# Seven slots of gathered rows, an in-place transposed one-hot, and an earlier order of loads and stores in a graph network kernel

## The edit

- `pre` has seven slots (`RING`) instead of four. A step's slot is `(4 * k + j) % 7`, which closes on itself since a loop body is 7 groups of 4 steps, and a gather waits for the softplus of seven steps before. `logs` has two slots instead of four, with the exponentials waiting for the message of two steps before; the d stores are staged in the two slots of `logs` and in `msg`.
- The destinations are loaded into `lhs`, and the transposed one-hot overwrites them there. `dst_b` is gone. The load of the destinations waits for the product of four steps before, as that of the edge features does; it waited for the one-hot alone.
- SyncE begins the ends and edge features of the first group before the s stores, and its destinations and table entries after the first eight of these. The d stores follow the s stores directly. GpSimd starts the stores of the group table and of the destinations in layer 1, which SyncE did, and clears `sums` after that. The edge weights and biases come through ScalarE's queue, and the node weights in three parts.
- Layer 1 makes its plan (`planned`) after 13 of the 25 double windows of the s table, not after all. The batch norm's square root and scale come after ScalarE's copies. Layer 2's residual additions into `x_t` go from the loop over the d table into the first 25 steps, one in each.

```diff
@@ buffers
-        dst_b = sb("dst_b", [P, SLOTS, STEP], F32)
-        pre = sb("pre", [P, SLOTS, TILES, 3 * F], F32)
-        logs = sb("logs", [P, SLOTS, TILES, F2], F32)
+        pre = sb("pre", [P, RING, TILES, 3 * F], F32)
+        logs = sb("logs", [P, 2, TILES, F2], F32)
+        d_stage = [logs[:, 0], logs[:, 1]] + [msg[:, h:h + 2]... for h in (0, 2)]
@@ sync
-            for c in range(STORES):
+            load_ends(0, 0)
+            for j in range(SLOTS):
+                load_edges(j, j * STEP)
+            for c in range(8):
                 sp.wait_ge(s_copied, ...)
                 store_rows(sp, s_dram, ..., c, s_out)
             if first:
-                sp.wait_ge(gen_ready, 2)
-                sp.dma_start(table_rows[GENERAL_AT:...]...).then_inc(table_out, 16)
-                sp.wait_ge(planned, 1)
-                sp.dma_start(table_rows[0:GROUPS + 1, :]...).then_inc(table_out, 16)
-                sp.dma_start(table_rows[TABLE_ROWS - 2:TABLE_ROWS, :]...).then_inc(table_out, 16)
                 sp.wait_ge(dst_out, 16)
                 sp.wait_ge(table_out, 48)
+            for j in range(SLOTS):
+                load_dst(j, j * STEP)
             bodies = n_bodies(sp)
+            load_table(at)
+            load_base(at, 0)
+            for c in range(8, STORES):
+                sp.wait_ge(s_copied, min(2 * c + 2, DOUBLES))
+                store_rows(sp, s_dram, pre[:, c % SLOTS], c, s_out)
+            for c in range(STORES):
+                sp.wait_ge(d_added, min(2 * c + 2, DOUBLES))
+                store_rows(sp, d_dram, d_stage[c % SLOTS], c, d_out)
+            for r in range(SLOTS):
+                sp.wait_ge(d_out[r], 16 * len(range(r, STORES, SLOTS)))
@@ sync, one group
                 for j in range(SLOTS):
-                    if isinstance(g, int) and g == 0 and j == 0:
-                        (the d stores and the wait for them)
-                    done(sp, s_hot_t, g, j, SLOTS)
-                    sp.dma_start(dst_b[WIN:P, j, :], ...).then_inc(dst_in[j], 16)
-                    done(sp, s_prod, g, j, SLOTS)
-                    sp.dma_start(lhs[0:FE, j, :], ...).then_inc(edge_in[j], 16)
+                    if not begins:
+                        done(sp, s_prod, g, j, SLOTS)
+                        load_dst(j, blk * GROUP + j * STEP)
+                        load_edges(j, blk * GROUP + j * STEP)
+                    load_rows(j, bases)
@@ gpsimd
-                    done(pool, s_soft, g, j, SLOTS)
+                    done(pool, s_soft, g, j, RING)
                     for i in range(TILES):
                         nc.gpsimd.indirect_dma_start(
-                            pre[:, j, i, 0:F2], None, s_dram,
+                            pre[:, slot(k, j), i, 0:F2], None, s_dram,
@@ scalar
-                done(act, s_msg, g, j, SLOTS)
+                done(act, s_msg, g, j, 2)
@@ vector
-                done(v, s_prod, g, j, SLOTS)
-                    ins = nc.vector.tensor_scalar(lhs[WIN:P, j, cols], dst_b[WIN:P, j, cols],
+                    ins = nc.vector.tensor_scalar(lhs[WIN:P, j, cols], lhs[WIN:P, j, cols],
```

More of the change, by code:

```diff
@@ L37 @@
 BODY = 7
+RING = 7
 EPAD = GROUPS * GROUP
@@ L85, in graph_layer @@
         table_ps = pre_ps[:].rearrange("p r k f -> p (r k f)").rearrange("p (b w f) -> p b w f", w=2, f=F2)
-        x_in, w_in, bias_in, rhs_in = each("x_in", CHUNKS), sem("w_in"), sem("bias_in"), sem("rhs_in")
+        d_stage = [logs[:, 0], logs[:, 1]] + [
+            msg[:, h:h + 2].rearrange("p s k f -> p (s k f)").rearrange("p (w f) -> p w f", f=F2) for h in (0, 2)]
+        x_in, bias_in, rhs_in = each("x_in", CHUNKS), sem("bias_in"), sem("rhs_in")
+        w_src_in, w_in = sem("w_src_in"), sem("w_in")
         x_ready = sem("x_ready")
@@ L104, in graph_layer @@
             converted, dst_out, table_out = sem("converted"), sem("dst_out"), sem("table_out")
-            flagged, totalled, plan = sem("flagged"), sem("totalled"), sem("plan_chain")
+            flagged, totalled, plan, fast_ready = sem("flagged"), sem("totalled"), sem("plan_chain"), sem("fast_ready")
             eps_added, rooted, bn_done, shifted = sem("eps_added"), sem("rooted"), sem("bn_done"), sem("shifted")
-            dst_i = sb("dst_i", [P, 2, ECOLS], I32)
-            dst_f = sb("dst_f", [P, ECOLS], F32)
-            below = sb("below", [P, ECOLS], F32)
+            late = pre[:, SLOTS:RING].rearrange("p s k f -> p (s k f)")
+            dst_i = late[:, 0:2 * ECOLS].bitcast(I32).rearrange("p (a c) -> p a c", a=2)
+            dst_f, below = late[:, 2 * ECOLS:3 * ECOLS], late[:, 3 * ECOLS:4 * ECOLS]
             bad = sb("bad", [P, 1], F32)
@@ L162, in n_bodies, with slot @@
                                   max_val=GENERAL_GROUPS // BODY - 1) + 1
-        def windows_of_store(c):
-            return min(4, NPAD // P - 4 * c)
+        def slot(k, j):
+            return (SLOTS * k + j) % RING
         def store_rows(sp, dram, rows, c, out):
-            n = windows_of_store(c)
+            n = min(4, NPAD // P - 4 * c)
             sp.dma_start(dram[c * 4 * P:(c * 4 + n) * P, :].rearrange("(w p) f -> p w f", p=P),
-                         rows[:, c % SLOTS, 0:n, 0:F2]).then_inc(out[c % SLOTS], 16)
+                         rows[:, 0:n, 0:F2]).then_inc(out[c % SLOTS], 16)
         @block.sync
@@ L174, in _ @@
             if first:
-                sp.dma_start(t["w_node"][:], d["w_node"].rearrange("l p f -> p l f")).then_inc(w_in, 16)
+                sp.dma_start(t["w_node"][:, 0, F2:2 * F2], d["w_node"][0, :, F2:2 * F2]).then_inc(w_src_in, 16)
                 for c in range(CHUNKS):
@@ L178, in _ @@
                                  ).then_inc(x_in[c], 16)
-                sp.dma_start(t["bias"][:], d["bias"].rearrange("(a l) f -> a l f", a=1).to_broadcast([P, 2, F2])
-                             ).then_inc(bias_in, 16)
+                    if c == 2:
+                        sp.dma_start(t["w_node"][:, 0, 0:F2], d["w_node"][0, :, 0:F2]).then_inc(w_in, 16)
+                sp.dma_start(t["w_node"][:, 1, :], d["w_node"][1]).then_inc(w_in, 16)
             else:
@@ L195, in _ @@
                                  ).then_inc(inv_in[c], 16)
[L196 to L200, removed]
-            for c in range(STORES):
-                sp.wait_ge(s_copied, min(2 * c + 2, DOUBLES))
-                store_rows(sp, s_dram, pre, c, s_out)
-            if first:
-                sp.wait_ge(gen_ready, 2)
-                sp.dma_start(table_rows[GENERAL_AT:GENERAL_AT + GENERAL_GROUPS, :].rearrange(
-                    "(w b) c -> w b c", b=GROUPS), gen_rows[:]).then_inc(table_out, 16)
-                sp.wait_ge(planned, 1)
[L209 to L218, removed]
             def entries(at, n, top):
@@ L227, in load_table, with load_ends, load_base, load_windows @@
                              ).then_inc(sp_tab_in, 16)
-            def load_group(row, block_no, k):
+            def load_ends(block_no, k):
                 sp.dma_start(ends[:, k, :, :], d["ends"][bass.ds(block_no * P, P), :].rearrange(
                     "p (t c) -> p t c", c=2)).then_inc(ends_in[k], 16)
+            def load_base(row, k):
                 sp.dma_start(base_i[:, k, :], table[bass.ds(row + 1, GPAIRS)].rearrange("(a c) -> a c", a=1)
                              .to_broadcast([P, GPAIRS])).then_inc(base_in[k], 16)
+            def load_windows(row):
+                sp.dma_start(wins[:], table[bass.ds(row, GPAIRS)].rearrange("(a c) -> a c", a=1)).then_inc(wins_in, 16)
@@ new lines, in load_dst, with load_edges, load_rows @@
+            def load_dst(j, edge):
+                sp.dma_start(lhs[WIN:P, j, :], t["dst_dram"][bass.ds(edge, STEP)].rearrange("(a c) -> a c", a=1)
+                             .to_broadcast([WIN, STEP])).then_inc(dst_in[j], 16)
+            def load_edges(j, edge):
+                sp.dma_start(lhs[0:FE, j, :], d["edge_t"][:, bass.ds(edge, STEP)]).then_inc(edge_in[j], 16)
+            def load_rows(j, bases):
+                for q in range(PAIRS):
+                    sp.dma_start(rhs[FE:P, j, q, :], d_dram[bass.ds(bases[PAIRS * j + q], WIN), :]
+                                 ).then_inc(d_in[j], 16)
@@ new lines, in _ @@
+            load_ends(0, 0)
+            for j in range(SLOTS):
+                load_edges(j, j * STEP)
+            for c in range(8):
+                sp.wait_ge(s_copied, 2 * c + 2)
+                store_rows(sp, s_dram, pre[:, c % SLOTS], c, s_out)
+            if first:
+                sp.wait_ge(dst_out, 16)
+                sp.wait_ge(table_out, 48)
+            for j in range(SLOTS):
+                load_dst(j, j * STEP)
+            bodies = n_bodies(sp)
+            at = sp.value_load(t["choice"][:, 1:2], min_val=0, max_val=GENERAL_AT * ROW)
@@ L235, in one @@
             def one(b, k):
                 g = group_no(b, k)
+                begins = isinstance(g, int) and g == 0
                 sp.wait_ge(sp_tab_in, g * 16 + 16)
@@ L241, in one @@
```

(114 more changed lines are left out.)

5 lines of the change are left out of this document (removed).

## What the kernel has to compute

```python
def _cgconv(x, src, dst, edge_attr, Wf, bf, Ws, bs, gamma, beta, rmean, rvar):
    z = jnp.concatenate([x[dst], x[src], edge_attr], axis=-1)      # 128 + 128 + 64
    msg = jax.nn.sigmoid(z @ Wf + bf) * jax.nn.softplus(z @ Ws + bs)
    summed = jax.ops.segment_sum(msg, dst, num_segments=n)
    cnt = jax.ops.segment_sum(jnp.ones((dst.shape[0],), x.dtype), dst, num_segments=n)
    out = summed / jnp.maximum(cnt, 1.0)[:, None]
    out = (out - rmean) * jax.lax.rsqrt(rvar + BN_EPS) * gamma + beta
    return out + x
x1 = _cgconv(x, src, dst, edge_attr, Wf1, bf1, ...)
x2 = _cgconv(x1, src, dst, edge_attr, Wf2, bf2, ...)
out = _layernorm(x + x2)
```

## Where the time went without the edit

| | us |
|---|---|
| median of 3 runs | 2275.51 (2272.91 to 2311.7) |
| the profiled execution, its own time | 2280.88 |
| its span in the profile | 2279.1 |
| TensorE matmul busy (share of the span) | 1557.7 (68%) |
| VectorE busy | 1661.3 (73%) |
| ScalarE busy | 1382.4 (61%) |
| GpSimd busy | 1619.9 (71%) |
| granted TensorE clock, mean | 0.814 of full speed |

### One profiled run, no edit

The page is one execution under the profiler, slowest core; times in us unless marked ns, Lnnn a source line. Parts: engine busy times, 40 slices in busy tenths (PEclk is TensorE's granted clock), DMA queues, the critical chain, the costliest instruction groups (busy, mean ns, idle before and its releaser), DMA issues. The chain is left out here.

```text
span 2279.1 us, 35513 instructions
## 1 busy us (share of the span) xinstructions
PE 1557.7 (68%) x7507; PEld 1336.7 (59%) x7507; DVE 1661.3 (73%) x3577; ACT 1382.4 (61%) x1690; POOL 1619.9 (71%) x1587
## 2 busy tenths in 40 slices
PE   7576776776666767677576776666677676666763
PEld 6465665665555656566465665555566565655652
DVE  3677777777777777777657777777777777777777
ACT  4466666666666666666426666666666666666664
POOL 3477777777777777777336777777777777777770
PEclk9888788778888788878798878878887777888785
DMA  8675666666666665566486666665666666666652
GB/s 280 208 191 172 172 178 175 168 173 176 172 177 175 171 179 172 171 179 177 123 277 180 186 176 173 174 179 170 176 177 170 174 176 171 181 175 175 173 156 65
DMA packets 266858, 402.90 MB, mean 177 GB/s; under 512 B 81121, under 2 KB 164270, under 8 KB 266671
## 3 DMA queue, kind: packets, MB, share of 16 engines
q0 software_dynamic: 75264, 205.62, 32.7%
q1 hardware_dynamic: 190974, 194.77, 28.7%
q10 hardware_dynamic: 434, 0.81, 0.1%
HBM read 370.94 MB, written 30.04 MB: 176 GB/s over the span
## 5 line engine op out<-in xcount | busy, mean ns | idle before, releaser
L328 POOL DMA_INDIRECT pre<-s_rows,ends x1568 | 1600.7, 1021 | 569.4 <-issue 448.9
L368 PE MATMUL pre_ps<-rhs,lhs 128*128 128x256 f32 x3136 | 1029.7, 485 | 647.0 <-DVE lhs L553 617.9
L368 PEld LDWEIGHTS pre_ps<-rhs,lhs 128*128 128x128 f32 x3136 | 715.7, 239 | 808.9 <-DVE lhs L553 518.1
L568 DVE TENSOR_TENSOR pre<-pre_ps,pre 128x1024 f32<-128x1024 f32 x392 | 479.3, 1223 | 367.5 <-DMA pre<-s_rows,ends 363.3
L426 ACT ACTIVATE pre<-pre 128x512 f32<-128x512 f32 x392 | 247.1, 630 | 787.9 <-DVE pre L568 780.6
L378 PEld LDWEIGHTS sum_ps<-hot,msg 128*128 128x128 f32 x3136 | 515.6, 226 | 51.1 <-DVE msg L580 11.4
L378 PE MATMUL sum_ps<-hot,msg 128*128 128x64 f32 x3136 | 482.5, 301 | 12.1 <-DVE msg L580 12.1
L431 ACT ACTIVATE logs<-pre 128x1024 f32<-128x1024 f32 x392 | 414.4, 1057 | 12.4
L437 ACT ACTIVATE logs<-logs 128x1024 f32<-128x1024 f32 x392 | 414.1, 1056 | 12.4
L553 DVE TENSOR_SCALAR lhs<-dst_b,base_f,part 64x256 f32<-64x256 f32 x784 | 303.1, 431 | 92.9 <-issue 55.4
L573 DVE SCALAR_TENSOR_TENSOR logs<-pre,logs 128x512 f32<-128x512 f32 x392 | 269.0, 686 | 1.8 <-ACT logs L437 1.7
(11 more groups left out here) (58 smaller groups left out, 180.6 us busy)
## 6 DMA issues: line engine op xcount, KB each, us to landing
dst_b<-dst_floats SPq DMA_DIRECT2D x392, 128.0 KB
lhs<-edge_cols SPq DMA_DIRECT2D x392, 128.0 KB
rhs<-d_rows SPq DMA_DIRECT2D x784, 64.0 KB
pre<-s_rows,ends POOLq DMA_INDIRECT x1568
s_rows<-pre SPq DMA_DIRECT2D x24, 512.0 KB, 4.2
d_rows<-logs SPq DMA_DIRECT2D x24, 512.0 KB, 6.1
out<-y_out SPq DMA_DIRECT2D x12, 256.0 KB, 2.3
sp_tab<-group_table SPq DMA_DIRECT2D x100, 0.0 KB
```

What stands on the lines that cost most here:

```text
L328: nc.gpsimd.indirect_dma_start(pre[:, j, i, 0:F2], None, s_dram, bass.IndirectOffsetOnAxis(ap=ends[:, k, j * TILES + i, 0:1], axis=0)).the ...
L368: ins = nc.tensor.matmul(pre_ps[:, j % 2, i, :], lhs[:, j, i * P:(i + 1) * P], rhs[:, j, i // 2, :], start=True, stop=True)
L568: nc.vector.tensor_tensor(pre[:, j, :, 0:F2], pre_ps[:, j % 2], pre[:, j, :, 0:F2], ALU.add).then_inc(s_pre[j], 1)
```

## Measured

Run time went down by 0.67%.

| | before | after |
|---|---|---|
| median, us | 2272.41 (8 runs) | 2256.81 (8 runs, 2254.72 to 2259.88) |
| ratio | | 0.9933, interval 0.9922 to 0.9945 |
| the profiled execution, its own time, us | 2280.88 | 2256.44 |
| its span, us | 2279.1 | 2254.7 |
| GpSimd busy, us | 1619.9 | 1613.2 |

The kernel became faster by 15.6 us, 0.7%. The forecast was 42 us less.

What follows compares the result with a forecast made beforehand. GpSimd issuing gathers was taken as the bound. Removing the 38.7 us stall plus some 4 us of a start was to save 40 to 46 us, at worst 30, giving 2233 us, between 2222 and 2255.

Steps and rivals of the forecast that it cites:

- some 4 us of earlier starts: At the start of the layers: gathers beginning sooner was to add some 4 us to the removed stall.
- the whole stall then goes: Before the 17th gather of each layer: waits of 19.11 and 19.57 us were to vanish, 38.7 us.
- The start of the gathers: First gather of each layer: to come 3 to 5 us sooner, with ends, edges and destinations already loaded.
- The first softplus: First step of each layer: its softplus, which frees a slot, was to come 5 to 8 us sooner.
- spare room: DMA engines, 60 to 80 us: at 247 GB/s against 316 at 20 to 40, they could take 12 more gathers.
- the issue of gathers on GpSimd bounds the kernel: Where the change acts: 1568 gathers of 1021 ns plus 0.29 us of issue, about 2050 us for 392 steps.
- the side on which the kernel would have become slower: All gathers: denser traffic and changed slots lengthen each from 1021 to 1060 ns, costing 61 us, time about 2295 us.
- fit into slack: GpSimd before the first gather: moved table stores and memsets fit its idle time, 33 us in layer 1.

## Looking back

### Why the prediction was wrong

It forecast 2233 us, 42 us less, from two gaps of 19 us before the 17th gather that would close and from some 4 us of earlier starts. The kernel took 2256.81 us, 15.6 us less.

**The main cause of the outcome.** The gain hangs on the three added slots of gathered rows, and about half of what they could bring was held back by one load. (Whether the slots would gain as much without the rest of the change, no run shows.) With the seven slots left in place but the gathers again waiting for the softplus of four steps before, the kernel took 2274.39 us, ratio to before 1.0010 (0.9997 to 1.0023). With the ends of the second group loaded beside those of the first, and nothing else changed, it took 2243.04 us, ratio 0.9877 (0.9858 to 0.9896) against 0.9933 for the change itself, and the gaps of 9.93 and 11.01 us before the 17th gather were gone.

**The step that failed: "the whole stall then goes", since the ends are already in.** Seven slots let 28 gathers run before the first softplus, but a group has only 16, and the diff brings forward the ends of the first group alone. The load for the second stands in SyncE's program behind the wait for all d stores, at 76.22 us, and landed at about 80. So the gaps of 19.11 and 19.57 us before the 17th gather shrank to 9.93 and 11.01, where the next condition in line held them, and did not vanish. The forecast counted the buffers that a gather needs and did not ask for its other input, though the row of the first gather named exactly that input as what it had waited for. Of the 40.2 us of idle time beyond the regular 0.30 us between gathers, 20.3 us stayed.

**The start of the gathers, forecast 3 to 5 us sooner, came later:** 50.50 us against 47.29 in layer 1, 60.9 against 59.5 us after layer 1's last gather in layer 2. Before, it waited for the ends; these were early now, but the s stores, the other condition, were late: SyncE began the last of them at 42.46 us against 34.23. The early loads of edge features and destinations were a cause of that: with both behind the d stores, the first gather came at 44.16 us. But the time stayed at 2256.07 us: the gathers then waited longer for the ends of the second group, and the 5.9 us by which the 17th gathers still came sooner in the trace don't show in the median. The later start was no loss that can be measured here.

**The first softplus, forecast 5 to 8 us sooner, came 0.8 us sooner** (83.99 us against 84.81; 0.7 us in layer 2). It waits for the d stores, and these found no spare room in the DMA engines. The forecast took 247 GB/s from 60 to 80 us for spare room. The kernel before, in ten-microsecond stretches (columns: TensorE, weight loads, VectorE, ScalarE and GpSimd busy, granted clock, DMA share, GB/s):

```profile
50.00:60.00 10.00, 10.00 (x37) 8.49 (x38) 7.25 (x11) 0.00 (x0) 7.56 (x9) 0.79 1.05 353
60.00:70.00 10.00, 3.52 (x17) 2.75 (x15) 3.52 (x7) 0.00 (x0) 5.65 (x6) 0.89 1.07 384
70.00:80.00 10.00, 3.75 (x8) 2.52 (x8) 2.04 (x6) 0.00 (x0) 0.00 (x0) 0.50 0.35 110
```

and after:

```profile
40.00:50.00 10.00, 9.40 (x45) 7.97 (x44) 6.17 (x13) 7.31 (x8) 0.00 (x0) 1.00 1.04 349
50.00:60.00 10.00, 10.00 (x47) 8.63 (x46) 8.55 (x14) 2.43 (x2) 7.37 (x8) 1.00 1.04 339
60.00:70.00 10.00, 1.94 (x9) 1.35 (x8) 4.48 (x11) 0.00 (x0) 7.56 (x9) 0.74 1.05 374
```

The 20 us had averaged a full stretch (share 1.07, 384 GB/s) with a nearly idle one (0.35, 110 GB/s) in which the first step went through its chain. After the change the engines are full from 40 to 70 us. So the d stores start sooner (43.03 us against 46.04) and end no sooner. When all gathers were held back until the d stores had landed, the stores ended 3.9 us sooner and the first softplus came 2.7 us sooner; when the first loads of edge features and destinations went behind the d stores, it came 3.7 us sooner in layer 1 (80.33 against 83.99). TensorE is close behind as a limit: it is busy for all of 50 to 60 us in the rows above, and even without the gathers its last node product ended at 61.9 us. The Trainium skill, on the page "DMA: Bandwidth & Descriptors", section "Where 436 GB/s comes from", gives about 358 GB/s as the limit of one core between HBM and SBUF; the 339 to 353 GB/s here agree with it, and the 374 and 384 GB/s of two stretches lie above it.

**Right:** that the issue of gathers on GpSimd bounds the kernel. The 17th gathers of the two layers start 6.0 and 7.8 us sooner after the change, and with 1.8 us of small waits that is the 15.6 us measured (that exactly by luck, since such sums were up to 6 us off the medians of the other runs); between them and the end, GpSimd waits for nothing but the regular 0.30 us. Right too that the denser traffic does not lengthen the gathers (mean 1015 ns against 1021), the side on which the kernel would have become slower, with gathers of 1060 ns; and that the stores of tables, the clearing of `sums` and layer 2's moved additions fit into slack. The in-place one-hot and the two buffers of `logs` cost nothing that shows: with the wait of four steps, everything else in place, the time was that of before.

With the ends of the second group loaded early as well, the kernel is 28 to 30 us faster than before, still short of 42. In its trace the 29th gathers, the first that wait for a softplus, start 17.5 and 18.2 us sooner than before, 35.7 in all. The forecast's 4 us of an earlier start did not come (49.73 us against 47.29 in layer 1), and 0.70 and 2.80 us of waiting stayed before the 29th; the other 6 us lie between trace and medians and aren't accounted for.

### What to carry to other kernels

When a deeper buffer is to close a gap, list every wait of the instruction behind it, for the first iteration that will use the new depth: a gather needs its slot and its indices, and the second was loaded in step with the old depth. Look at DMA room in stretches no longer than the phase in question, since a mean over a full and an idle stretch looks like room. And loads that are begun early are not free while stores that others wait for fill the same engines: they pay only if what waits for them would otherwise be the last.

### What the runs showed of the hardware

One VectorE instruction took an eighth of its time once GpSimd's memsets no longer ran beside it. It turns the destinations from int32 to float32, 128 x 784, at the start of layer 1. VectorE and GpSimd in the timeline of the kernel before, and then after:

```profile
7.41 4.56 DVE L467 CAST dst_f<-dst_i 128x784 f32<-128x784 int32 x1 [6.35 <-DMA dst_i<-destinations]
...
6.13 5.43 POOL L292 MEMSET sums<- 128x6400 f32 x1
```

```profile
6.71 0.57 DVE L495 CAST pre<-pre 128x784 f32<-128x784 int32 x1 [5.65 <-DMA pre<-destinations]
...
7.59 0.61 POOL L321 DMA_DIRECT2D dst_floats<-pre  x1 [3.49 <-DVE pre L495]
```

Before, it took 4.56 us and ended at 11.97, 0.4 us after GpSimd's memset that ran beside it (6.13 to 11.56). After, with the memsets moved behind it and GpSimd at nothing but starting DMAs, it took 0.57 us. The Trainium skill's page "GPSIMD Engine Reference", section "Specifications", says that the two engines share their interfaces to SBUF, with contention for VectorE instructions in a 2-port mode or with two SBUF inputs; 784 elements a partition in 0.57 us, 1.4 elements a ns against the 0.8 of `pre<-pre_ps,pre` (1024 in 1.22 us), agree with an instruction of the first kind. No run here varied this alone (the change also gave the instruction other buffers), and it was off the path that sets the time.

The first product of a layer also runs on a slowed clock. In layer 1, from 70 to 80 us the granted clock was 0.50 of full, 1.2 GHz, after 12.6 us without a matmul in the kernel before (from 63.5 us on, when the d table was done). Its eight matmuls took 3.75 us there, and those of the fourth step, at 87.42 us, 1.99 us. It lies on the chain to the first softplus, and nothing in the change touches it.

The gathers, which bound the kernel, are not all alike, and what the long ones have in common can be read from the traces. GpSimd and VectorE in a stretch of the changed kernel:

```profile
604.36 1.22 DVE L592 TENSOR_TENSOR pre<-pre_ps,pre 128x1024 f32<-128x1024 f32 x1 [0.90 <-DMA pre<-s_rows,ends]
604.57 0.95 POOL L349 DMA_INDIRECT pre<-s_rows,ends  x1 [0.30 <-issue]
...
605.83 1.37 POOL L349 DMA_INDIRECT pre<-s_rows,ends  x1 [0.30 <-issue]
...
606.63 0.68 DVE L604 TENSOR_TENSOR msg<-logs 128x512 f32<-128x512 f32 x1
```

Over the whole trace of the changed kernel, 687 gathers overlap in time with VectorE's product for the message (`msg<-logs`) or its transposed one-hot (`lhs<-lhs,base_f,part`), and 430 of them take more than 1.00 us, 1.48 at most; of the 881 that overlap with neither, one does, and their mean is 0.946 us. In the six traces together 2578 of 2587 gathers of more than 1.00 us overlap with one of the two. A gather beside the addition of product and gathered rows, as the one at 604.57 us, keeps its 0.95. In the changed kernel the time above 0.945 us comes to about 110 us over all gathers, seven times what the change gained, and a part of the layers' spread of 997.3 to 1005.6 us is how many gathers meet these two instructions. That they hold the gathers up is read from this coincidence; no run took either of them away.
